# Local attention before the rotation: ScalarE scales the keys head by head out of PSUM, VectorE scales only the queries

### What is the reference?

```python
HEADS, DIM_HEAD, INNER = 8, 64, 512
def _layer(x, wqkv, qs, ksc, ...):                      # x: 2 x 1024 x 128, float32
    h = shift_token(x)
    qkv = h @ wqkv                                      # 128 -> 3 * 512
    q, k, v = jnp.split(qkv, 3, axis=-1)
    ...
    q = l2norm(q) * qs                                  # t / clip(norm of each head's 64, 1e-12)
    k = l2norm(k) * ksc
    q, k = rotary_xpos(q, k)                            # q * cos * scale + rotate_half(q) * sin * scale
    o = local_attention(q, k, v)
    ...
```

### What was edited?

The PSUM banks 0 to 5 are given out anew: queries take banks 0 and 1 in turn, values always bank 2, keys banks 3, 4 and 5 in turn. ScalarE no longer copies the keys unscaled. It waits for the inverse lengths and then copies the keys of each head, 128x64, with the head's inverse length as the scale operand (one number a partition, in SBUF): eight instructions a tile. VectorE multiplies only the 512 columns of the queries and waits for the scaled keys before it rotates. Its clamp and reciprocal for tile t+1 are moved from the start of that tile's rotation to the end of the one before. TensorE projects two tiles ahead where it projected three ahead. Squares are taken in two instructions, since their banks no longer adjoin.

```diff
--- before.py
+++ after.py
@@ -2118,11 +2118,12 @@
             if t == 1:
                 pe.wait_ge(k.sem("xT_ready"), (calls + 1) * GROUPS)
                 pe.wait_ge(k.sem("lf_high"), (ll + 1) * GROUPS)
-            if t >= 2:
-                pe.wait_ge(k.sem("lf_kept"), tile + t - 1)
-            for part in range(3):
-                o = pe.matmul(k.ps[:, 3 * (t % 2) + part, :], k.xT[:, t * P:(t + 1) * P], b["wqkv"][:, part, :],
-                              start=True, stop=True)
+            if t:
+                pe.wait_ge(k.sem("lf_kept"), tile + t)
+            if t >= 3:
+                pe.wait_ge(k.sem("lf_scaled"), tile + t - 2)
+            for part, bank in enumerate((t % 2, 3 + t % 3, 2)):
+                o = pe.matmul(k.ps[:, bank, :], k.xT[:, t * P:(t + 1) * P], b["wqkv"][:, part, :], start=True, stop=True)
             o.then_inc(k.sem("lf_projected"), 1)
 
         def turn(t):
@@ -2138,11 +2139,11 @@
                                  k.ident[:, :])
             o.then_inc(k.sem("lf_turned"), 1)
 
-        for t in range(3):
+        for t in range(2):
             project(t)
         for t in range(TILES):
-            if t + 3 < TILES:
-                project(t + 3)
+            if t + 2 < TILES:
+                project(t + 2)
             turn(t)
 
         pe.wait_ge(k.sem("lf_keys"), tile + TILES)
@@ -2278,33 +2279,47 @@
 
         def keep(t):
             a.wait_ge(k.sem("lf_projected"), tile + t + 1)
-            qk = k.ps[:, 3 * (t % 2):3 * (t % 2) + 2, :]
             if t >= 2:
                 a.wait_ge(k.sem("lf_summed"), tile + t - 1)
-            a.activation(b["qsq"][:, t % 2, :].rearrange("p (a b) -> p a b", a=2), qk, ACT.Square)\
-                .then_inc(k.sem("lf_squares"), 1)
+            for part, bank in enumerate((t % 2, 3 + t % 3)):
+                o = a.activation(b["qsq"][:, t % 2, part * INNER:(part + 1) * INNER], k.ps[:, bank, :], ACT.Square)
+            o.then_inc(k.sem("lf_squares"), 1)
             if t >= TPG:
                 a.wait_ge(k.sem("lf_rotated"), tile + t - TPG + 1)
-            a.activation(b["qk"][:, t % TPG, :].rearrange("p (a b) -> p a b", a=2), qk, ACT.Copy)
-            a.activation(b["v"][:, t + 1, :], k.ps[:, 3 * (t % 2) + 2, :], ACT.Copy).then_inc(k.sem("lf_kept"), 1)
+            a.activation(b["qk"][:, t % TPG, 0:INNER], k.ps[:, t % 2, :], ACT.Copy)
+            a.activation(b["v"][:, t + 1, :], k.ps[:, 2, :], ACT.Copy).then_inc(k.sem("lf_kept"), 1)
 
         def lengths(t):
             a.wait_ge(k.sem("lf_summed"), tile + t + 1)
             a.activation(b["norms"][:, t % 2, :], b["norms"][:, t % 2, :], ACT.Sqrt).then_inc(k.sem("lf_lengths"), 1)
 
-        keep(0)
-        keep(1)
-        lengths(0)
-        for t in range(TILES):
-            if t + 2 < TILES:
-                keep(t + 2)
-            if t + 1 < TILES:
-                lengths(t + 1)
+        def scale_keys(t):
+            a.wait_ge(k.sem("lf_inverses"), tile + t + 1)
+            for h in range(HEADSL):
+                o = a.activation(b["qk"][:, t % TPG, INNER + h * HDL:INNER + (h + 1) * HDL],
+                                 k.ps[:, 3 + t % 3, h * HDL:(h + 1) * HDL], ACT.Copy,
+                                 scale=b["norms"][:, t % 2, HEADSL + h:HEADSL + h + 1])
+            o.then_inc(k.sem("lf_scaled"), 1)
+
+        def keys(t):
             a.wait_ge(k.sem("lf_turned"), tile + t + 1)
             for half, (dst, first) in enumerate((("qT", 0), ("kT", P))):
                 o = a.activation(b[dst][:, :, t * P + first:t * P + first + P],
                                  k.ps[:, 6 + half, :].rearrange("p (a b) -> p a b", a=PAIRS), ACT.Copy)
             o.then_inc(k.sem("lf_keys"), 1)
+
+        keep(0)
+        lengths(0)
+        keep(1)
+        for t in range(TILES):
+            scale_keys(t)
+            if t + 1 < TILES:
+                lengths(t + 1)
+            if t:
+                keys(t - 1)
+            if t + 2 < TILES:
+                keep(t + 2)
+        keys(TILES - 1)
         a.wait_ge(k.sem("lf_rotated"), tile + TILES)
         use_table(k, a, ACT.Exp)
 
@@ -2414,16 +2429,19 @@
             v.tensor_reduce(b["norms"][:, t % 2, :], b["qsq"][:, t % 2, :].rearrange("p (h d) -> p h d", d=HDL), X_AXIS,
                             ALU.add).then_inc(k.sem("lf_summed"), 1)
 
-        def rotate(t):
+        def invert(t):
             norms = b["norms"][:, t % 2, :]
             v.wait_ge(k.sem("lf_lengths"), tile + t + 1)
             v.tensor_scalar(norms, norms, 1e-12, None, ALU.max)
             v.drain()
-            v.reciprocal(norms, norms)
+            v.reciprocal(norms, norms).then_inc(k.sem("lf_inverses"), 1)
             v.drain()
-            qk = b["qk"][:, t % TPG, :].rearrange("p (h d) -> p h d", d=HDL)
-            v.tensor_tensor(qk, qk, bc(norms, HDL), ALU.mult)
+
+        def rotate(t):
+            queries = b["qk"][:, t % TPG, 0:INNER].rearrange("p (h d) -> p h d", d=HDL)
+            v.tensor_tensor(queries, queries, bc(b["norms"][:, t % 2, 0:HEADSL], HDL), ALU.mult)
             v.drain()
+            v.wait_ge(k.sem("lf_scaled"), tile + t + 1)
             qk, swapped, turned = (x.rearrange("p (a h d) -> p a h d", a=2, d=HDL)
                                    for x in (b["qk"][:, t % TPG, :], b["swp"][:, t % 2, :], b["qr"][:, t % 2, :]))
             if t >= 2:
@@ -2438,10 +2456,13 @@
             v.tensor_tensor(keys, keys, b["swp"][:, t % 2, INNER:2 * INNER], ALU.add).then_inc(k.sem("lf_rotated"), 1)
 
         add_squares(0)
+        invert(0)
         for t in range(TILES):
             if t + 1 < TILES:
                 add_squares(t + 1)
             rotate(t)
+            if t + 1 < TILES:
+                invert(t + 1)
         v.wait_ge(k.sem("lf_keys"), tile + TILES)
 
         def maxima(u):
```

### Where does the old version spend its time?

One profiled execution on the slowest core, in us unless ns is written; L12 is line 12 of the kernel. 1 busy time (PEld: TensorE's weight loads), 2 busy tenths in 40 slices (PEclk: granted clock), 3 DMA queues, 4 the chain that ended last, 5 costly groups with the idle time before them and its releaser, 6 DMA issues.

```text
span 3982.4 us, 54357 instructions
## 1 busy us (share of the span) xinstructions
PE 3153.1 (79%) x18272; PEld 2043.9 (51%) x18272; DVE 2194.5 (55%) x5910; ACT 1586.4 (40%) x3901; POOL 292.9 (7%) x480
## 2 busy tenths in 40 slices
PE   4699999557977969997897796483529379899699
PEld 4444445536945944434684694482329334444344
DVE  1376765257557555766755754246434455566545
ACT  2466665235635623554554562021112112255322
POOL 2100000110000000000000000302030300011000
PEclk8899999778999988998898897696669689899699
DMA  4200000420000000000000001361017225000044
GB/s 147 89 1 1 1 1 1 131 86 2 10 20 2 10 16 1 1 1 30 4 8 20 2 9 56 112 181 62 3 72 210 60 69 122 23 1 1 3 103 111
DMA packets 105731, 177.38 MB, mean 45 GB/s; under 512 B 30336, under 2 KB 76288, under 8 KB 100864
## 3 DMA queue, kind: packets, MB, share of 16 engines
q1 hardware_dynamic: 96992, 156.70, 14.0%
q0 software_dynamic: 7424, 16.86, 1.4%
q10 hardware_dynamic: 1056, 0.52, 0.0%
HBM read 149.05 MB, written 20.53 MB: 43 GB/s over the span
## 4 chain that ended last, share of the span: by engine, by line
PE 67%; DVE 15%; POOL 4%; DMA 4%; issue 4%; ACT 3%; DVEq 2%; SPq 0%; ACTq 0%; POOLq 0%
PE ps L1588 6%; PE ps L936 5%; PE ps L1331 3%; PE ps L633 3%; PE ps L2158 3%; PE ps L645 3%; PE ps L658 3%; PE ps L950 3%; PE ps L964 3%; PE ps L1599 3%; PE ps L2194 3%; PE ps L2190 2%; POOL slots_in L333 2%; POOL arena L339 2%; PE ps L2176 2%
## 5 line engine op out<-in xcount | busy, mean ns | idle before, releaser
L950 PE MATMUL ps<-arena 32*128 32x512 f32 (+3 forms) x1024 | 328.5, 580 | 10.4 <-ACT arena L1068 10.2
L936 PE MATMUL ps<-arena 32*128 32x512 f32 (+3 forms) x1024 | 328.0, 594 | 10.0 <-DVE arena L1119 4.9
L1068 ACT ACTIVATE arena<-ps 128x512 f32<-128x512 f32 (+3 forms) x384 | 199.1, 549 | 275.1 <-DVE ps L1155 138.3
L2319 ACT ACTIVATE arena<-arena 128x192 f32<-128x192 f32 x512 | 226.4, 443 | 137.9 <-DVE arena L2452 137.9
L1588 PE MATMUL ps<-xT,arena 128*128 128x512 f32 x544 | 255.1, 592 | 1.4 <-ACT arena L233 1.4
L763 DVE TENSOR_REDUCE arena<-ps 128x2 f32<-128x1024 f32 x128 | 156.8, 1225 | 124.9 <-PE ps L633 124.6
L2134 PE MATMUL ps<-ident,arena 128*128 128x128 f32 x1024 | 145.8, 301 | 92.2 <-DVE arena L2438 88.4
L2134 PEld LDWEIGHTS ps<-ident,arena 128*128 128x128 f32 x1024 | 133.5, 210 | 138.1 <-DVE arena L2438 137.8
L2452 DVE CUSTOM_DVE_ANT_0 arena<-ps,arena 128x192 f32<-128x192 f32 x512 | 152.4, 354 | 88.6 <-PE ps L2158 69.1
L936 PEld LDWEIGHTS ps<-arena 32*128 32x128 f32 x1024 | 146.1, 197 | 106.5 <-DVE arena L1122 61.3
L2124 PE MATMUL ps<-arena,xT 128*128 128x512 f32 x384 | 182.2, 617 | 12.6 <-DMA arena<-in_lf_scales 7.9
(11 more groups left out here) (308 smaller groups left out, 6899.8 us busy)
## 6 DMA issues: line engine op xcount, KB each, us to landing
arena<-in_l_w SPq DMA_DIRECT2D x80, 512.0 KB, 4.2
arena<-gates_dram SPq DMA_DIRECT2D x64, 512.0 KB, 6.5
arena<-in_l_w SPq DMA_DIRECT2D x48, 514.0 KB, 4.5
arena<-slots_in SPq DMA_DIRECT2D x32, 256.0 KB, 3.1
arena<-in_l_w SPq DMA_DIRECT2D x34, 192.0 KB, 2.4
slots_out<-arena SPq DMA_DIRECT2D x20, 260.0 KB, 5.7
arena<-arena SPq DMA_DIRECT2D x68, 64.0 KB, 2.1
slots_in<-arena POOLq DMA_DIRECT2D x16, 256.0 KB, 10.6
```

Of the source, the lines that this page charges most:

```text
L936: pe.matmul(k.ps[:, MAX_BANKS[mm % len(MAX_BANKS)], 0:cols], b["q"][group(j), g, bt * SEQ + t * P:bt * SEQ + (t + 1) * P], b["k"][group(j) ...
L950: o = pe.matmul(k.ps[:, bank, first:SEQ], b["k"][group(j), g, bt * SEQ + t * P:bt * SEQ + (t + 1) * P], b["q2"][group(j), it % 2, first:SE ...
L1068: a.activation(to[:, first:SEQ], k.ps[:, bank, first:SEQ], ACT.Exp).then_inc(k.sem("fa_exp"), 1)
L2319: o = a.activation(b["p"][:, u % 2, h, :], b["s"][:, u % 2, h, :], ACT.Exp, scale=-1.0, bias=b["negmax"][:, u % 2, h:h + 1], accum_out=b[" ...
```

### What were the times without the change?

| | |
|---|---|
| time, median of 3 runs | 3983.21 us (3978.34 to 3993.75) |
| the profiled execution's own time | 3984.15 us |
| its span in the profile | 3982.4 us, granted TensorE clock 0.878 of full speed |
| busy in the whole span | TensorE 3153.1 us (79%), VectorE 2194.5 us (55%), ScalarE 1586.4 us (40%) |
| VectorE line 2425 in the whole span (the multiplication by the inverse lengths) | 64 instructions, 1224 to 1227 ns each |
| ScalarE in the first layer's tiles, mean of one | squares (line 2284) 1029 ns, queries and keys (2288) 1038 ns, values (2289) 624 ns, root (2293) 243 ns, two copies out of banks 6 and 7 (2305) 594 ns each |
| granted clock in four stretches with these tiles (855 to 960, 1175 to 1280, 1880 to 1985, 2140 to 2260 us) | 0.94, 0.97, 0.90, 0.91 |

### Did it help?

The edit hardly moved the run time (+0.34%).

The changed kernel takes 4001.89 us (median of 8 executions, 3995.57 to 4008.11), the kernel before 3985.72 us beside it (8 executions, 3978.34 to 3995.04). The medians lie 16.2 us apart. The ratio estimated from all these executions is 1.0034 with a 95% interval of 1.0023 to 1.0046, which makes the changed kernel slower by 13.6 us, between 9 and 18. The forecast was 29 us faster.

The account below looks back on a forecast made before the run. VectorE was taken as the limit at 6.11 us a tile; a period near 5.65 us would gain 0.45 us a tile, 29 us in 64 tiles, hence 3954 us, range 3940 to 3980 us.

Parts of the forecast that it names:

- the closed round of work over two tiles: Turning, projection, keeping, scaling and rotation, tied by the shorter lead, were put at 11.1 to 11.4 us for two tiles.
- forecast period of 5.65 us: Expected time between last additions of successive tiles on VectorE, down from 6.11 us, a gain of 0.45 us a tile.
- VectorE bounds the stage: VectorE, hardly idle, limits the tile; multiplying 512 columns instead of 1024 removes 0.54 us a tile, 34 us over 64 tiles.
- Eight scaled copies of 128x64: ScalarE's new key copies were estimated at 0.20 to 0.26 us apiece, 1.7 to 2.1 us a tile.
- ScalarE's tile becomes about 5 us: ScalarE's work for a tile, about 4.1 us before, was to become about 5 us, under the new 5.6 us period.
- The way to the other side: Copies over 0.3 us apiece, VectorE waiting 0.6 us or more a tile, round 12.7 us, period 6.35 us, about 3995 us.

### Why was the prediction wrong?

Two things failed. The gain did not come, because the closed round of work over two tiles (last addition, turning, next projection, squares and copies, scaled copies, rotation) takes 12.09 us and not the 11.1 to 11.4 us of the prediction: the 60 periods are 2.7 us shorter in all, where the forecast period of 5.65 us would have made them 26 us shorter. And the time went up, because each of the four layers starts later, which the prediction did not price.

The main cause of the slower time is this start. The changed kernel has one PSUM bank for values, and the wait for it stands ahead of all three matmuls of a tile, so each of the first projections of a layer waits until ScalarE has copied the values of the tile before (2.25 and 2.15 us of idle time). ScalarE in turn squares and copies tile 1 before it scales the keys of tile 0. Some of these projections also run in part at a granted clock of 1.2 GHz and take 4.5 us for 2.8 us. The last addition of a layer's first tile comes 2.9 us later on the mean, 11.5 us over four layers, and the ends are 1.0 us longer. Adding the two waits alone to the kernel before lengthened its starts by 16.5 us and made it 17.5 us slower (1.0044, 1.0030 to 1.0058), while its mean period stayed at 6.1 us. The single bank is not enough to cause this: with the wait moved to just ahead of the matmul of the values, and ScalarE's copies moved behind the scaled copies, the starts took 54.3 us, for 57.2 us before the change. Which of these two moves brings them back was not tried apart.

Point by point:

- *VectorE bounds the stage, and half of its multiplication is removed: 0.54 us a tile, 34 us.* Right as to the engine's work: 1225 ns became 682 ns, and VectorE is busy 34 us less in all. Wrong as to the end: VectorE's idle time took all but 2.7 us of it.
- *Eight scaled copies of 128x64 take 1.7 to 2.1 us.* Right: 1.77 to 1.78 us for eight in the timeline, one after another at (1.77 - 0.36) / 7 = 0.20 us. The Trainium skill, in "ScalarE: Activation LUTs", section "What ACT_TABLE_LOAD costs", gives 186 ns + 0.833 ns a column, 93 ns more for a pointer operand, and 93 ns of overlap between neighbours. By it a copy would take an estimated 332 ns and start 239 ns after the last one; the trace has 364 ns and 200 ns, a longer instruction with more overlap, and the measurement decides.
- *ScalarE's tile becomes about 5 us.* By the table the sum is 4.12 - 0.52 + 1.7 to 2.1, so 5.3 to 5.7 us, no longer clearly under a period of 5.6 us. It did not bind all the same, because neighbouring instructions overlap: ScalarE was busy 74.8 us of the 100 us from 860 us on, 4.5 us a tile.
- *The round of turning, projection, keeping, scaling and rotation takes 11.1 to 11.4 us for two tiles.* This is the step that failed. The round was named, and its size was wrong: 12.09 us, so a period of 6.04 us. The prediction gives the total alone. Added up from rows of the kernel before, the round is 0.69 us (last addition), 2.6 (turning), 2.74 (projection), 2.17 (squares and both copies), 1.7 to 2.1 (scaled copies) and 2.50 (the rest of the rotation), an estimate of 12.4 to 12.8 us, a little too much since neighbours overlap. Which link was taken too short cannot be told. A projection is three matmuls but six records in the trace, and half of it would give 11.0 to 11.4 us; that fits, but it is not shown. With the whole sum nearly all of the gain is gone before the kernel runs.
- *The start of a layer* did not stand in the sum at all. The diff shows it: the projection of tile 1 waits for the copy of tile 0's values where it waited for nothing. At four layers and 2.9 us each it outweighs what 60 periods give back.
- *The way to the other side* was to be copies of over 0.3 us apiece and a round of 12.7 us. Its own period of 6.35 us would have given about 3999 us, not the 3995 us stated. The time did end on the other side, but the copies cost 0.20 us apiece. They are one link of the round of 12.09 us, and not the only one that can be taken out of it. With one plain copy in place of the eight the steady period was 5.66 and 5.77 us; with all eight kept, the copies of queries and values moved behind them and the wait for the bank moved to just ahead of the values' matmul, it was the same, and the kernel took 3972.27 us, 0.9972 of before (0.9957 to 0.9987). Conversely, the new banks and the shorter lead alone, with no scaled copy, gave 12.92 us for two tiles and a kernel 1.0093 of before (1.0068 to 1.0117).

So the change does relieve VectorE, but with an order of work on ScalarE that ties the rotation of tile t+1 to the projection of tile t+2. With those two moves the four layers were 19 us shorter than before, more than half of the gain on the changed kernel coming from their starts and ends; the longest round is then the one through VectorE's sum of squares, 11.43 us for two tiles. By all executions that kernel is 11 us faster than before (5 to 17), by the two profiled ones 16.6 us, so single executions do not fix the sum any closer. That kernel has short starts and the granted clock does not go on falling, but the second period of each layer is 7.2 to 8.8 us; not settled is whether this one can be had at 5.7 us too. When the values of tile 1 were sent to an unused bank, the starts shortened by 11.9 us in all, but the periods became 21.3 us longer as the granted clock fell again and again (1.0046 of before, 1.0030 to 1.0063).

### What carries over to other kernels?

Before work is moved from the limiting engine to another, write down the closed rounds in the new order, with every instruction that stands ahead of the moved one in its engine's queue, and add up each round by durations from the rows; the period is the longest round divided by the tiles that it spans, not the busy time of the busiest engine. Count a float32 matmul by its rows (six records for three matmuls here). Price the start of each short pipeline by itself: with 16 tiles a layer, 3 us at the start cancel 0.2 us in each period. And a wait for a buffer is best put just ahead of the one instruction that needs it.

### What did the runs show of the hardware?

The granted clock can fall once in every round of a pipeline and keep doing so. With the start's waits removed, TensorE turned a tile at 1.2 GHz once in each round (3.32 us for 2.05 us) after idling 1.85 to 2.02 us for VectorE, and the round grew from 12.09 to 13.73 us; stretches of 4 us with a clock of 0.57 to 0.60 began at 1182, 1195, 1209 and 1223 us, one in each round. This lasted for most of two layers and did not set in in the other two. In the changed kernel, with idle times of 0.59 and 1.36 us before the turnings, the granted clock was 1.00 from 1180 to 1200 us. The Trainium skill, in "TensorE: Matmul & The Clock Gate", section "HAM oscillation — how this bites in real kernels", tells of a kernel whose waits for DMA put the clock down in every step of a loop. These rows agree that such a loop of waits and clock exists, with waits for VectorE in place of DMA.
